# Expert stage: weights as the loaded operand of the first layer, its result on features

## The chip, the cores and the metric

The kernel runs on one core of a Trainium2 chip. The metric is device time in microseconds, the median of several executions; lower is better. One more execution was taken with the hardware profiler, and the rows below are from it.

## What is computed

One layer of a graph network (3125 nodes, 50000 edges, attention with 4 heads) is followed by a layer of 8 experts, of which each node takes 2. The change touches the experts alone:

```python
E, top_k = 8, 2                         # D = 1024, F = 512
top_v, top_i = jax.lax.top_k(gate_scores, top_k)
gate_probs = jax.nn.softmax(top_v, axis=-1)
comb = jnp.sum(jax.nn.one_hot(top_i, E) * gate_probs[..., None], axis=-2)
h = jax.nn.gelu(jnp.einsum('bsd,edf->ebsf', x, W1) + b1[:, None, None, :], approximate=False)
eo = jnp.einsum('ebsf,efd->ebsd', h, W2) + b2[:, None, None, :]
out = jnp.einsum('ebsd,bse->bsd', eo, comb)
```

## The kernel before

The kernel is written without a planner: each engine has its own program, and semaphores that are waited for by hand set the order. The stages follow each other in blocks: projection, edge terms, message sums, layer output with scores, routing, experts. The last begins some 1508 us after the start.

Routing sorts the 6250 pairs of node and expert into 56 tiles (`XTILES`) of 128 slots, each tile of one expert. For one tile `i` the stage does this:

- GpSimd gathers 128 rows of x (`gather`, two float16 parts of 1024 features each) into `xg`, one tile ahead. It also fetches the 128 output rows into `y` and puts them back after the sum (`fetch`, `put`).
- TensorE turns the 16 pieces of 128 x 128 (`turn`, L1869) into `tr_ps`, and ScalarE copies them to `xgT` (`take_x`, L1755), with features on partitions.
- `first` (L1802) multiplies by W1. Numbers are split into a high and a low float16 part, and three products (high by high, high by low, low by high) stand for one; so it is 8 k times 3 products. The loaded operand (LDWEIGHTS) is a piece of `xgT`, the streamed one is 512 columns of the weights `w_p`, and the sum `h_ps` has slots on partitions and 512 features in columns.
- VectorE takes the scale `WS` out and adds b1, which lies on every partition (`b1_b`, 2 MB), into `h_b` (L1735). ScalarE applies Gelu to `h_g` (L1763) and writes its high part (L1765), VectorE the low part (L1738).
- TensorE turns the 8 pieces of h (`turn_h`, L1828) into `ht_ps`, and ScalarE copies them to `hT` (L1771).
- `second` (L1817) multiplies `hT`, the loaded operand, by 512 columns of W2 in each of two halves (n = 0 and 1), 12 matmuls each, into `o_ps`. VectorE adds b2 (`take`, L1725) and the gated result to `y` (L1728).

TensorE's own order in the body of tile i is: `first(i)`, `second(i-1)` half 0, `turn(i+1)`, `second(i-1)` half 1, `turn_h(i)`. The body is written twice in a hardware loop, for the even and the odd tile; the first two and the last two tiles stand outside.

The weights of an expert (4 MB in float32) are loaded by SyncE (`load_weights`, L1377) and split by ScalarE (`high`, L1384) and VectorE (`low`, L1391) into one of three buffers of `w_p`. Which buffer `q` a tile uses is read at run time from a word per tile (`tile_word`, L1635), so the address of a piece of weights is computed by TensorE's sequencer:

```python
w = w_p[:, bass.ds(q, 1), b, k // per, (k % per) * FF:(k % per + 1) * FF].squeeze(1)
ins = pe.matmul(h_ps[:, :], xgT[:, p, a, k, :], w, start=(k == 0 and a == b), stop=(k == KD - 1 and a == 1))
```

Splitting is done in tiles that a flag in the word marks, half an expert in each. The b2 row of a tile's expert is spread over 128 partitions by a DMA of 512 KB that SyncE issues ahead of the weight loads in its body (L1670).

Of the kernel before, what the change touches and what calls it, by code (L numbers as in the profile page):

```python
# [33 lines left out]
F16 = mybir.dt.float16  # L34
# [4 lines left out]
P = 128  # L39
# [129 lines left out]
def program(nc, x, src, dst, W, att_src, att_dst, bias, Wp, sim, temp, W1, b1, W2, b2, out):  # L169
# [17 lines left out]
    def sbuf(c, name, shape, dt=F32):  # L187
        return c.enter_context(nc.sbuf_tensor(name, shape, dt))
# [6 lines left out]
    with ctx:  # L195
# [17 lines left out]
        scores = sbuf(ctx, "scores", [ROWS, BLOCKS, NX])  # L213
        tokT = sbuf(ctx, "token_of_slot", [P, XTILES], I32)
        gateT = sbuf(ctx, "gate_of_slot", [P, XTILES])


        x_i = sbuf(ctx, "tile_experts", [1, 5, XTILES], I32)
# [486 lines left out]
        with ExitStack() as c:  # L705
# [40 lines left out]
            with nc.Block() as block:  # L746
                @block.sync
                def _(sp):
                    def load(i, p):
                        if i >= 2:  # L750
                            sp.wait_ge(s_grp, GR * (i - 1))
                        for t, d in ((lo_b, lo_d), (dl_b, dloc_d)):
                            sp.dma_start(t[p], d[CHUNK * i:CHUNK * (i + 1), :].partition_broadcast(P)).then_inc(s_row[p], 16)

                    for i in range(1, 8):
                        load(i, i % 2)

                @block.vector
                def _(dve):
# [582 lines left out]


        expert_ctx = ExitStack()
        b1_b = sbuf(expert_ctx, "b1_b", [P, NX, FF])
        w_f = sbuf(expert_ctx, "w_f", [P, WPIECES, WCOLS])
        w_p = sbuf(expert_ctx, "w_p", [P, 3, 2, WPIECES, WCOLS], F16)
        s_b1, s_w, s_whi, s_wlo = sem("xp_b1"), sem("xp_w"), sem("xp_whi"), sem("xp_wlo")
        xi = sbuf(expert_ctx, "xi", [P, 4, 1], I32)


# [41 lines left out]
        with ExitStack() as c:  # L1393
# [48 lines left out]
            with nc.Block() as block:  # L1442
                @block.sync
                def _(sp):
                    sp.dma_start(tcol[:, 0:1], temp.partition_broadcast(ROWS)).then_inc(s_t, 16)
                    load_weights(sp, 0, w_f, s_w)
                    sp.dma_start(b1_b[:, :, :].rearrange("p e f -> p (e f)"), b1.rearrange("e f -> (e f)").partition_broadcast(P)).then_inc(s_b1, 16)
                    load_weights(sp, 1, second_f, s_w1)

                @block.gpsimd  # L1450
# [163 lines left out]


        with expert_ctx, ExitStack() as c:
            h_b = sbuf(c, "h_b", [P, FF])
            h_g = sbuf(c, "h_g", [P, FF])
            h_s = sbuf(c, "h_s", [P, 2, FF], F16)
            y = sbuf(c, "x_y", [P, 2, D])  # L1620
            b2_t = sbuf(c, "b2_t", [P, 2, D])
            tr_ps = c.enter_context(nc.psum_tensor("x_tr", [P, 2, KD, P], F16))
            ht_ps = c.enter_context(nc.psum_tensor("x_ht", [P, 2, KF, P], F16))
            h_ps = psum(c, "x_h", [P, FF])
            o_ps = psum(c, "x_o", [P, 2, D])
            s_c, s_xo = sem("xp_clear"), sem("xp_xo")
            s_y = [sem(f"xp_y{p}") for p in range(2)]
# [1 line left out]
            s_ob = sem("xp_ob")  # L1629
            s_st = [sem(f"xp_st{p}") for p in range(2)]  # L1630
            s_xT, s_h, s_hb, s_gel = sem("xp_xT"), sem("xp_h"), sem("xp_hb"), sem("xp_gelu")
            s_hi, s_lo, s_ht, s_hT, s_o, s_eo = sem("xp_hi"), sem("xp_lo"), sem("xp_ht"), sem("xp_hT"), sem("xp_o"), sem("xp_eo")

            def tile_value(eng, n, i, **bounds):
                return eng.value_load(x_i[:, n, i:i + 1] if isinstance(i, int) else x_i[:, n, bass.ds(i, 1)], **bounds)  # L1635
# [27 lines left out]
            with nc.Block() as block:  # L1663
                @block.sync
                def _(sp):
                    def body(i, j, p):
                        e, _, _, _, _, ahead = tile_word(sp, i)
                        if not early(i, 2):
                            wait_apart(sp, s_met, s_ob, i - 1)
                        sp.dma_start(b2_t[:, p, :], b2[bass.ds(e, 1), :].rearrange("a d -> (a d)").partition_broadcast(P)).then_inc(s_b2[p], 16)  # L1670
                        if early(i, 1):
                            sp.wait_ge(s_wlo, WPIECES)
                            load_weights(sp, 2, w_f, s_w)
                        else:
                            with sp.If(ahead == 1):
                                e_ago = tile_value(sp, 2, i, min_val=0, max_val=NX - 4)
                                sp.wait_ge(s_wlo, WPIECES * (e_ago + 3))
                                load_weights(sp, e_ago + 3, w_f, s_w)
                    steps(sp, XTILES, body)
# [37 lines left out]

                @block.vector
                def _(dve):
                    dve.wait_ge(s_b1, 16)  # L1720

                    def take(i, j, p):
                        dve.wait_ge(s_o, i + 1)
                        dve.wait_ge(s_b2[p], 16 * (j + 1))
# [4 lines left out]

                    def body(i, j, p):  # L1730
                        e, _, _, flag, flag_ago, _ = tile_word(dve, i)
                        dve.wait_ge(s_h, i + 1)
                        if not early(i, 1):
                            dve.wait_ge(s_gel, i)
                        dve.scalar_tensor_tensor(h_b[:, :], h_ps[:, :], 1.0 / WS, b1_b[:, bass.ds(e, 1), :].squeeze(1),  # L1735
                                                 ALU.mult, ALU.add).then_inc(s_hb, 1)
                        dve.wait_ge(s_hi, i + 1)
                        dve.tensor_tensor(h_s[:, 1, :], h_g[:, :], h_s[:, 0, :], ALU.subtract).then_inc(s_lo, 1)  # L1738
                        if not early(i, 1):
                            take(i - 1, j - 1 + p, 1 - p)  # L1740
                        if early(i, 1):
                            low(dve, range(WPIECES), 1, 1, second_f)
                        else:
                            split(dve, low, i, e, flag, flag_ago)
# [5 lines left out]
                def _(act):  # L1750
# [5 lines left out]

                    def body(i, j, p):
                        e, _, _, flag, flag_ago, _ = tile_word(act, i)
                        act.wait_ge(s_hb, i + 1)
                        if not early(i, 1):  # L1760
                            act.wait_ge(s_lo, i)
                            act.wait_ge(s_ht, i)
                        act.activation(h_g[:, :], h_b[:, :], ACT.Gelu).then_inc(s_gel, 1)  # L1763
                        act.wait_ge(s_gel, i + 1)
                        act.activation(h_s[:, 0, :], h_g[:, :], ACT.Copy).then_inc(s_hi, 1)  # L1765
                        if not (isinstance(i, int) and i == XTILES - 1):
                            take_x(i + 1, 1 - p)
                        act.wait_ge(s_ht, i + 1)
                        if not early(i, 2):
                            act.wait_ge(s_o, i - 1)  # L1770
                        act.activation(hT[:, p, :, :, :], ht_ps[:, :, :, :], ACT.Copy).then_inc(s_hT, 1)  # L1771
                        if early(i, 1):
                            act.wait_ge(s_w1, 32)
                            high(act, range(WPIECES), 1, second_f)
                        elif not (isinstance(i, int) and i == XTILES - 1):
                            act.wait_ge(s_o, i)
                            if early(i, 2):
                                act.wait_ge(s_wlo, 2 * WPIECES)
                            split(act, high_of, i, e, flag, flag_ago)
                    take_x(0, 0)  # L1780
                    steps(act, XTILES, body, tail=2)

                @block.tensor
                def _(pe):
# [6 lines left out]
                    def first(i, p):  # L1791
# [1 line left out]
                        e, q, q_ago, _, _, _ = tile_word(pe, i)  # L1793
                        pe.wait_ge(s_wlo, WPIECES * (e + 1))
                        pe.wait_ge(s_xT, i + 1)
                        if not early(i, 1):
                            pe.wait_ge(s_hb, i)
                        per = WCOLS // FF
                        for k in range(KD):
                            for a, b in ((0, 0), (0, 1), (1, 0)):  # L1800
                                w = w_p[:, bass.ds(q, 1), b, k // per, (k % per) * FF:(k % per + 1) * FF].squeeze(1)
                                ins = pe.matmul(h_ps[:, :], xgT[:, p, a, k, :], w, start=(k == 0 and a == b), stop=(k == KD - 1 and a == 1))  # L1802
                        ins.then_inc(s_h, 1)
                        return q_ago

                    def second(i, p, q, n):

                        if n == 0:
                            pe.wait_ge(s_hT, i + 1)
                            if not early(i, 2):  # L1810
                                pe.wait_ge(s_eo, i - 1)
                        per = WCOLS // D
# [6 lines left out]
                        if n == 1:  # L1819
                            ins.then_inc(s_o, 1)  # L1820

                    def turn_h(i):
                        pe.wait_ge(s_lo, i + 1)
                        if not early(i, 1):
                            pe.wait_ge(s_hT, i)
                        for part in range(2):
                            for f in range(KF):
                                ins = pe.transpose(ht_ps[:, part, f, :], h_s[:, part, f * P:(f + 1) * P], ident16[:, :])  # L1828
                        ins.then_inc(s_ht, 1)

                    def body(i, j, p):
                        q_ago = first(i, p)
                        if not early(i, 1):
# [2 lines left out]
                            turn(i + 1, 1 - p, 16 * (j + 1 + p))  # L1836
                        if not early(i, 1):
                            second(i - 1, 1 - p, q_ago, 1)
                        turn_h(i)
                    turn(0, 0, 16)  # L1840
                    steps(pe, XTILES, body, tail=2)
                    _, q, _, _, _, _ = tile_word(pe, XTILES - 1)
# [52 lines left out]
```

## Time and profile before

| what | value |
|---|---|
| median of 3 runs | 2212.48 us (2212.43 to 2216.13) |
| the profiled execution | 2210.0 us, its span 2208.0 us |
| TensorE matmuls, share of the span | 1908.1 us, 86% |
| VectorE, ScalarE, GpSimd | 1499.8, 1133.6, 871.4 us |
| mean granted TensorE clock | 0.931 of full |

A busy time is the union of an engine's instructions. A matmul's own duration holds its latency, so the distance of two starts says how fast a run goes, and the last one's duration has to be taken off. Loads of weights (PEld) run beside matmuls. Instructions of a sequencer, such as the computing of an address, have a q behind the engine's name and are not counted as busy.

### The profile page before, as it was taken

Reading aid. Unit: us, or ns where it says so; the run is one execution under the profiler, and the core shown is the slowest. Engines: PE = TensorE matmul, PEld = TensorE weight load, DVE = VectorE, ACT = ScalarE, POOL = GpSimd, SP = SyncE. Lnnn points to the kernel's source line nnn. Section 1 sums busy time; section 2 is a strip of 40 time slices with the busy share of each in tenths; the row PEclk is TensorE's granted clock in tenths of the full one; section 3 lists DMA queues with packets and bytes.
Section 4 is the critical chain, followed back from the end, with each engine's and each line's share of the span. In section 5 each row is a group of like instructions: output and inputs, shape, how many; then the busy total and the mean of one; then the engine's idle time right before and its main releaser. Section 6 shows DMA issues by size and latency. Waiting matters only on the chain. (4 is left out here: it accounts for less than half of the span.)

```text
span 2208.0 us, 53834 instructions
## 1 busy us (share of the span) xinstructions
PE 1908.1 (86%) x14846; PEld 1300.7 (59%) x14847; DVE 1499.8 (68%) x4361; ACT 1133.6 (51%) x2499; POOL 871.4 (39%) x1357
## 2 busy tenths in 40 slices
PE   6999967555899999999997688856999999999997
PEld 4666645553588887888786455533455454555553
DVE  7988858887777777777776899966444443453333
ACT  4444521110578887888786666635453443443332
POOL 1020019990366666666663111102333332332332
PEclk9999987557999999999999899977999999999999
DMA  7444534420599999999997777754655655655542
GB/s 278 129 148 143 182 109 165 166 82 1 179 355 354 345 364 356 348 357 356 347 359 281 206 218 220 223 192 179 238 204 194 240 189 205 234 167 168 176 156 69
DMA packets 136017, 490.18 MB, mean 222 GB/s; under 512 B 17250, under 2 KB 17458, under 8 KB 133760
## 3 DMA queue, kind: packets, MB, share of 16 engines
q0 software_dynamic: 99168, 347.42, 45.9%
q1 hardware_dynamic: 36768, 141.71, 17.9%
q8 instruction: 47, 0.77, 0.1%
q14 instruction: 34, 0.28, 0.0%
HBM read 419.17 MB, written 81.17 MB: 227 GB/s over the span
## 5 line engine op out<-in xcount | busy, mean ns | idle before, releaser
L1117 PE MATMUL main_ps<-rows,O 128*128 128x256 f16 x4992 | 574.6, 273 | 48.4 <-DVE acc L1053 29.3
L1100 ACT ACTIVATE O<-O,pk 128x128 f16<-128x128 f16 x1664 | 499.7, 387 | 122.2 <-DVE O L1070 120.0
L1117 PEld LDWEIGHTS main_ps<-rows,O 128*128 128x128 f16 x4992 | 464.1, 98 | 116.2 <-DVE acc L1053 34.4
L1039 POOL DMA_INDIRECT rows<-projected,idx x416 | 395.2, 950 | 196.7 <-issue 79.7
L1074 DVE TENSOR_SCALAR O<-O,pk 128x128 f16<-128x128 f16 x1664 | 320.3, 269 | 14.8
L1802 PE MATMUL x_h<-w_p,gram 128*128 x1344 | 303.8, 383 | 16.8 <-DVE w_p L1391 8.3
L1817 PE MATMUL x_o<-w_p,gram 128*128 x1344 | 308.0, 379 | 1.4 <-ACT gram L1771 1.4
L1851 PE MATMUL pj_ps<-gram,xsT 128*125 128x512 f16 x1200 | 270.1, 385 | 8.1 <-ACT xsT L400 4.1
L1802 PEld LDWEIGHTS x_h<-w_p,gram 128*128 128x128 f16 x1344 | 131.0, 99 | 166.9 <-issue 25.3
L1851 PEld LDWEIGHTS pj_ps<-gram,xsT 128*125 128x125 f16 x1200 | 163.4, 139 | 102.6 <-DVE gram L594 5.9
L1817 PEld LDWEIGHTS x_o<-w_p,gram 128*128 128x128 f16 x1344 | 129.2, 98 | 147.1 <-issue 1.6
L1700 POOL DMA_INDIRECT out_dram<-x_y,xi x56 | 57.5, 1026 | 347.7 <-DVE x_y L1728 339.6
L1763 ACT ACTIVATE h_g<-h_b 128x512 f32<-128x512 f32 x56 | 35.3, 630 | 297.7 <-DVE h_b L1735 297.7
L1725 DVE SCALAR_TENSOR_TENSOR x_o<-x_o,b_t 128x1024 f32<-128x1024 f32 x56 | 69.0, 1232 | 159.7 <-PE x_o L1817 120.6
L806 POOL TENSOR_SCALAR hi_oh<-iota_row,hiT 128x25 f32<-128x25 f32 x416 | 156.7, 436 | 19.8 <-DVE pick L778 8.6
L1860 PE MATMUL n_pj<-gram,PK 128*128 128x512 f16 (+3 forms) x900 | 153.4, 330 | 1.9 <-ACT PK L1313 1.9
L1070 DVE TENSOR_SCALAR O<-iota,pk 128x128 f16<-128x128 f16 x416 | 113.6, 273 | 59.0 <-PE small_ps L1122 31.2
L1755 ACT ACTIVATE gram<-x_tr 128x2048 f16<-128x2048 f16 x56 | 104.8, 1871 | 50.7 <-PE x_tr L1869 50.7
L1860 PEld LDWEIGHTS n_pj<-gram,PK 128*128 128x128 f16 x900 | 83.6, 99 | 68.7 <-issue 2.9
L1735 DVE SCALAR_TENSOR_TENSOR h_b<-x_h,b_b 128x512 f32<-128x512 f32 x56 | 38.7, 690 | 106.3 <-PE x_h L1802 103.0
L376 POOL DMA_DIRECT2D projected_f<-xp_f x25 | 13.2, 527 | 243.1 <-ACT xp_f L394 243.1
L816 ACT ACTIVATE d_p<-d_ps 128x64 f32 (+1 forms) x104 | 23.2, 223 | 154.7 <-PE d_ps L859 154.6
(348 smaller groups left out, 2600.7 us busy)
## 6 DMA issues: line engine op xcount, KB each, us to landing
w_f<-in_L_ffn_W_dram SPq DMA_DIRECT2D x14, 2048.0 KB, 13.9
b_t<-in_L_ffn_b_dram SPq DMA_DIRECT2D x56, 512.0 KB, 3.8
projected_f<-xp_f POOLq DMA_DIRECT2D x25, 500.0 KB, 3.7
projected<-xp POOLq DMA_DIRECT2D x25, 500.0 KB, 4.6
out_dram<-n_x POOLq DMA_DIRECT2D x25, 500.0 KB, 7.9
x_after_gnn_normed<-PK POOLq DMA_DIRECT2D x25, 500.0 KB, 4.4
xt<-in_x_dram SPq DMA_DIRECT2D x24, 512.0 KB, 3.4
n_own<-projected_f SPq DMA_DIRECT2D x24, 512.0 KB, 6.6
```

The source lines that it names most:

```text
L806: ins = pool.tensor_scalar(hi_oh[:, p, u, :], iota_row[:, 0:HI], hiT[:, v:v + 1], None, ALU.is_equal)
L1039: pool.indirect_dma_start(out=rows[:, 4 * p + k, :, :].rearrange("k n d -> k (n d)"), out_offset=None, in_=xp_d[:, :], in_offset=bass.Indi ...
L1070: dve.tensor_scalar(O[:, k, 0, :], iota16[:, :], pk[:, p, k, 0:1], None, ALU.is_equal).then_inc(s_oh, 1)
L1074: ins = dve.tensor_scalar(O[:, k, 1 + h, :], O[:, k, 0, :], pk[:, p, k, 1 + h:2 + h], None, ALU.mult)
L1100: ins = act.activation(O[:, k, 1 + HEADS + h, :], O[:, k, 0, :], ACT.Copy, scale=pk[:, p, k, w:w + 1])
L1117: pe.matmul(main_ps[:, h * C:(h + 1) * C], O[:, k, 1 + HEADS * a + h, :], rows[:, 4 * p + k, b, h * C:(h + 1) * C], start=first and h % 2 ...
L1725: dve.scalar_tensor_tensor(o_ps[:, p, :], o_ps[:, p, :], 1.0 / WS, b2_t[:, p, :], ALU.mult, ALU.add).then_inc(s_ob, 1)
L1755: act.activation(xgT[:, p, :, :, :], tr_ps[:, :, :, :], ACT.Copy).then_inc(s_xT, 1)
L1802: ins = pe.matmul(h_ps[:, :], xgT[:, p, a, k, :], w, start=(k == 0 and a == b), stop=(k == KD - 1 and a == 1))
L1817: ins = pe.matmul(o_ps[:, p, n * 512:(n + 1) * 512], hT[:, p, a, f, :], w, start=(f == 0 and a == b), stop=(f == KF - 1 and a == 1))
L1851: ins = pe.matmul(out, lhs[:, a, k, :], rhs[:, b, k, :], start=(k == 0 and a == b), stop=(k == last - 1 and a == 1))
L1860: ins = pe.matmul(out[:, cols], lhs[:, a, k, :], rhs[:, b, k, cols], start=(k == 0 and a == b), stop=True, skip_group_check=True)
```

## The change

The first layer's operands are exchanged: a piece of 128 x 128 of the weights is loaded, and the 128 slots of `xgT` are streamed. The result has features on partitions, so it lies as `second` needs it. Gelu takes scale and bias (now one number per partition, `b1T`, copied for the tile's expert into `b1_t`) and is applied in four pieces; the two parts are written straight to `hT`. The turns of h, their PSUM tile and their copy are dropped. `h_ps` gets two buffers. b1 is loaded in its turned form by SyncE during the edge stage, and the load of 2 MB is dropped. The b2 row is issued by ScalarE, between the high part and the copy of the next tile's x.

```diff
@@ edge stage, SyncE
                     for i in range(1, 8):
                         load(i, i % 2)
+                    with nc.allow_non_contiguous_dma("4096 numbers, once"):
+                        sp.dma_start(b1T[:, :, :].rearrange("p e f -> p (e f)"), b1.rearrange("e (f p) -> p (e f)", p=P)).then_inc(s_b1, 16)
@@ routing stage, SyncE
                     load_weights(sp, 0, w_f, s_w)
-                    sp.dma_start(b1_b[:, :, :].rearrange("p e f -> p (e f)"), b1.rearrange("e f -> (e f)").partition_broadcast(P)).then_inc(s_b1, 16)
                     load_weights(sp, 1, second_f, s_w1)
@@ expert stage, tiles
-            h_b = sbuf(c, "h_b", [P, FF])
-            h_g = sbuf(c, "h_g", [P, FF])
-            h_s = sbuf(c, "h_s", [P, 2, FF], F16)
+            b1_t = sbuf(c, "b1_t", [P, KF])
+            h_g = sbuf(c, "h_g", [P, KF, P])
-            ht_ps = c.enter_context(nc.psum_tensor("x_ht", [P, 2, KF, P], F16))
-            h_ps = psum(c, "x_h", [P, FF])
+            h_ps = psum(c, "x_h", [P, 2, FF])
@@ SyncE
-                        e, _, _, _, _, ahead = tile_word(sp, i)
-                        if not early(i, 2):
-                            wait_apart(sp, s_met, s_ob, i - 1)
-                        sp.dma_start(b2_t[:, p, :], b2[bass.ds(e, 1), :].rearrange("a d -> (a d)").partition_broadcast(P)).then_inc(s_b2[p], 16)
+                        ahead = tile_word(sp, i)[5]
@@ VectorE
-                    dve.wait_ge(s_b1, 16)
...
-                        dve.wait_ge(s_h, i + 1)
-                        if not early(i, 1):
-                            dve.wait_ge(s_gel, i)
-                        dve.scalar_tensor_tensor(h_b[:, :], h_ps[:, :], 1.0 / WS, b1_b[:, bass.ds(e, 1), :].squeeze(1),
-                                                 ALU.mult, ALU.add).then_inc(s_hb, 1)
                         dve.wait_ge(s_hi, i + 1)
-                        dve.tensor_tensor(h_s[:, 1, :], h_g[:, :], h_s[:, 0, :], ALU.subtract).then_inc(s_lo, 1)
+                        dve.tensor_tensor(hT[:, p, 1, :, :], h_g[:, :, :], hT[:, p, 0, :, :], ALU.subtract).then_inc(s_lo, 1)
@@ ScalarE
+                        if not early(i, 1):
+                            act.wait_ge(s_gel, i)
+                        act.activation(b1_t[:, :], b1T[:, bass.ds(e, 1), :].squeeze(1), ACT.Copy).then_inc(s_hb, 1)
+                        act.wait_ge(s_h, i + 1)
                         act.wait_ge(s_hb, i + 1)
                         if not early(i, 1):
                             act.wait_ge(s_lo, i)
-                            act.wait_ge(s_ht, i)
-                        act.activation(h_g[:, :], h_b[:, :], ACT.Gelu).then_inc(s_gel, 1)
+                        for f in range(KF):
+                            ins = act.activation(h_g[:, f, :], h_ps[:, p, f * P:(f + 1) * P], ACT.Gelu, bias=b1_t[:, f:f + 1], scale=1.0 / WS)
+                        ins.then_inc(s_gel, 1)
                         act.wait_ge(s_gel, i + 1)
-                        act.activation(h_s[:, 0, :], h_g[:, :], ACT.Copy).then_inc(s_hi, 1)
+                        if not early(i, 2):
+                            act.wait_ge(s_o, i - 1)
+                        act.activation(hT[:, p, 0, :, :], h_g[:, :, :], ACT.Copy).then_inc(s_hi, 1)
+                        if not early(i, 2):
+                            wait_apart(act, s_met, s_ob, i - 1)
+                        act.dma_start(b2_t[:, p, :], b2[bass.ds(e, 1), :].rearrange("a d -> (a d)").partition_broadcast(P)).then_inc(s_b2[p], 16)
                         if not (isinstance(i, int) and i == XTILES - 1):
                             take_x(i + 1, 1 - p)
-                        act.wait_ge(s_ht, i + 1)
-                        if not early(i, 2):
-                            act.wait_ge(s_o, i - 1)
-                        act.activation(hT[:, p, :, :, :], ht_ps[:, :, :, :], ACT.Copy).then_inc(s_hT, 1)
@@ TensorE, first
-                        if not early(i, 1):
-                            pe.wait_ge(s_hb, i)
+                        if not early(i, 2):
+                            pe.wait_ge(s_gel, i - 1)
                         per = WCOLS // FF
-                        for k in range(KD):
-                            for a, b in ((0, 0), (0, 1), (1, 0)):
-                                w = w_p[:, bass.ds(q, 1), b, k // per, (k % per) * FF:(k % per + 1) * FF].squeeze(1)
-                                ins = pe.matmul(h_ps[:, :], xgT[:, p, a, k, :], w, start=(k == 0 and a == b), stop=(k == KD - 1 and a == 1))
+                        for f in range(KF):
+                            for k in range(KD):
+                                at_col = (k % per) * FF + f * P
+                                for a, b in ((0, 0), (0, 1), (1, 0)):
+                                    w = w_p[:, bass.ds(q, 1), b, k // per, at_col:at_col + P].squeeze(1)
+                                    ins = pe.matmul(h_ps[:, p, f * P:(f + 1) * P], w, xgT[:, p, a, k, :], start=(k == 0 and a == b), stop=(k == KD - 1 and a == 1))
@@ TensorE, second
-                            pe.wait_ge(s_hT, i + 1)
+                            pe.wait_ge(s_lo, i + 1)
@@ TensorE, body
-                        turn_h(i)
```

## Rows read from the trace of the kernel before

**Rows 1.** The page, engines: busy time, share of the span, instructions.

```profile
PE 1908.1 (86%) x14846; PEld 1300.7 (59%) x14847; DVE 1499.8 (68%) x4361; ACT 1133.6 (51%) x2499; POOL 871.4 (39%) x1357
```

**Rows 2.** Windows, expert stage: length, busy time of each engine, granted clock, DMA share, GB/s.

```profile
2000.00:2100.00 100.00, 100.00 (x624) 51.87 (x622) 34.41 (x35) 36.19 (x34) 28.30 (x41) 1.00 0.51 170
```

**Rows 3.** Timeline of an undisturbed tile: start, us, engine, line, operation, count, idle before.

```profile
1999.77 1.06 PE L1869 MATMUL x_tr<-ident,gram 128*128 128x128 f16 x16
2000.66 2.75 PE L1817 MATMUL x_o<-w_p,gram 128*128 x12
2000.86 1.88 ACT L1755 ACTIVATE gram<-x_tr 128x2048 f16<-128x2048 f16 x1 [1.28 <-PE x_tr L1869]
2003.25 0.61 PE L1828 MATMUL x_ht<-ident,h_s 128*128 128x128 f16 x8
2003.70 5.34 PE L1802 MATMUL x_h<-w_p,gram 128*128 x24
...
2015.40 0.81 PE L1802 MATMUL x_h<-w_p,gram 128*128 x3
```

**Rows 4.** Timeline: `first` of tiles 0, 3 and 55, and the last `second`.

```profile
1517.71 7.05 PE L1802 MATMUL x_h<-w_p,gram 128*128 x24 [8.28 <-DVE w_p L1391]
...
1559.94 2.33 PE L1802 MATMUL x_h<-w_p,gram 128*128 x10 [0.70 <-ACT gram L1755]
...
2179.20 5.34 PE L1802 MATMUL x_h<-w_p,gram 128*128 x24
...
2191.58 3.63 PE L1817 MATMUL x_o<-w_p,gram 128*128 x16 [1.41 <-ACT gram L1771]
```

**Rows 5.** Line of `first`, whole run: count, ns min/median/max, first and last start.

```profile
L1802 PE MATMUL x_h<-w_p,gram x1344: 379/379/634, 1517.7 to 2184.2; 128*128 x192
L1802 PEldq FUSED_REGOPS  x896: 46/46/51, 1517.6 to 2180.5; - x180
```

**Rows 6.** Line of `first` in the window 2002.9 to 2004.95 of one tile.

```profile
L1802 PEldq FUSED_REGOPS  x16: 46/46/46, 2003.0 to 2004.9; - x16
...
L1802 PE MATMUL x_h<-w_p,gram x6: 379/379/379, 2003.7 to 2004.8; 128*128 x6
```

**Rows 7.** Another tile: lines of `first` (1786.05 to 1788.1) and `second` (to 1790.8).

```profile
L1802 PEldq FUSED_REGOPS  x16: 46/46/46, 1786.1 to 1788.0; - x16
...
L1817 PEldq FUSED_REGOPS  x8: 46/46/60, 1788.4 to 1790.3; - x8
```

**Rows 8.** Short matmuls: scores of the stage before (timeline, then its tile) and turns.

```profile
1363.56 1.18 PE L1851 MATMUL n_sc<-Msim,PK 128*128 128x96 f16 x24
...
L1851 PEld LDWEIGHTS n_sc<-Msim,PK x600: 97/98/151, 1231.7 to 1459.5; 128*128 128x128 f16 x150
L1851 PE MATMUL n_sc<-Msim,PK x600: 206/206/287, 1231.8 to 1459.5; 128*128 128x96 f16 x150
...
L1869 PE MATMUL x_tr<-ident,gram x896: 216/219/230, 1508.4 to 2176.1; 128*128 128x128 f16 x180
```

**Rows 9.** ScalarE groups by shape: busy us, mean ns, idle before.

```profile
L1771 ACT ACTIVATE gram<-x_ht 128x1024 f16<-128x1024 f16 x56 | 57.3, 1023 | 50.7 <-PE x_ht L1828 50.2
...
L1763 ACT ACTIVATE h_g<-h_b 128x512 f32<-128x512 f32 x56 | 35.3, 630 | 297.7 <-DVE h_b L1735 297.7
...
L735 ACT ACTIVATE gram<-d_ps 128x128 f16<-128x128 f32 x9 | 2.3, 276 | 16.7 <-PE d_ps L1851 16.7
```

**Rows 10.** SyncE's line of the b2 row: ns min/median/max.

```profile
L1670 SPq DMA_DIRECT2D b_t<-in_L_ffn_b_dram x56: 337/338/1552, 1509.0 to 2180.6; - x56
```

**Rows 11.** GB/s in 40 slices of 440 to 500 us; the 2 MB load; routing's end.

```profile
GB/s 435 435 337 5 0 0 0 0 0 0 11 151 399 373 435 426 453 36 0 0 0 0 0 0 0 0 0 0 0 0 0 5 0 0 0 0 0 0 0 0
...
b_b<-in_L_ffn_b_dram SPq DMA_DIRECT2D x1, 2048.0 KB, 19.2
...
1507.61 0.22 DVE L1595 COPY gate_of_slot<-gate_ps 128x56 f32<-128x56 f32 x1 [1.13 <-PE gate_ps L1612]
```

**Rows 12.** Windows of other stages: columns as in the second group.

```profile
400.00:450.00 50.00, 29.18 (x372) 26.36 (x372) 42.70 (x67) 6.85 (x31) 46.61 (x124) 0.50 0.37 148
1300.00:1400.00 100.00, 85.08 (x804) 55.44 (x805) 95.39 (x206) 62.92 (x87) 11.49 (x22) 1.00 0.75 220
```

More of the change, by code:

```diff
@@ L215, in program @@
         gateT = sbuf(ctx, "gate_of_slot", [P, XTILES])
+        b1T = sbuf(ctx, "b1_turned", [P, NX, KF])
+        s_b1 = sem("xp_b1")
         x_i = sbuf(ctx, "tile_experts", [1, 5, XTILES], I32)
@@ L1344, in program @@
         expert_ctx = ExitStack()
-        b1_b = sbuf(expert_ctx, "b1_b", [P, NX, FF])
         w_f = sbuf(expert_ctx, "w_f", [P, WPIECES, WCOLS])
         w_p = sbuf(expert_ctx, "w_p", [P, 3, 2, WPIECES, WCOLS], F16)
-        s_b1, s_w, s_whi, s_wlo = sem("xp_b1"), sem("xp_w"), sem("xp_whi"), sem("xp_wlo")
+        s_w, s_whi, s_wlo = sem("xp_w"), sem("xp_whi"), sem("xp_wlo")
         xi = sbuf(expert_ctx, "xi", [P, 4, 1], I32)
@@ L1631, in program @@
             s_xT, s_h, s_hb, s_gel = sem("xp_xT"), sem("xp_h"), sem("xp_hb"), sem("xp_gelu")
-            s_hi, s_lo, s_ht, s_hT, s_o, s_eo = sem("xp_hi"), sem("xp_lo"), sem("xp_ht"), sem("xp_hT"), sem("xp_o"), sem("xp_eo")
+            s_hi, s_lo, s_o, s_eo = sem("xp_hi"), sem("xp_lo"), sem("xp_o"), sem("xp_eo")
             def tile_value(eng, n, i, **bounds):
@@ L1779, in body @@
                             split(act, high_of, i, e, flag, flag_ago)
+                    act.wait_ge(s_b1, 16)
                     take_x(0, 0)
@@ L1820, in second @@
                             ins.then_inc(s_o, 1)
[L1822 to L1829, printed above, removed]
                     def body(i, j, p):
```

## The prediction, made before the change was run

> **What bounds the kernel now.** I read the page first: TensorE is busy for 86% of the span [rows 1], and the change lies in the expert stage, the last 690 us. There the windows show TensorE busy for 100.00 of 100 us at the full granted clock, VectorE and ScalarE for about a third [rows 2]. So of this stage I need TensorE's own order, and the timeline gives it: in an undisturbed tile `first` begins at 2003.70 and the next at 2015.40, a period of 11.70 us [rows 3]. That is matmul after matmul. A run of 24 matmuls of 512 columns takes 5.34 us of which the last one's own 0.379 is latency, so one starts every (5.34 - 0.379)/23 = 0.2157 us [rows 3, 5]; the 16 turns start every (1.06 - 0.219)/15 = 0.056 us [rows 3, 8]. 48 x 0.2157 + 24 x 0.056 = 10.35 + 1.34 = 11.70: nothing is left for waiting. Over the stage, tile 3 begins at 1559.94 and tile 55 at 2179.20, 11.909 us per tile over 52 tiles [rows 4]; the 0.21 above 11.70 are tiles in which new weights are split, where VectorE and ScalarE come late. The three tiles of the start take 42.2 us.
>
> The second thing to see is TensorE's sequencer, which feeds the queue that the array works from. The line of `first` has 896 address computations (FUSED_REGOPS), 16 a tile for 24 matmuls [rows 5]: the streamed weights lie at a place that depends on the tile's buffer q, and each of the 16 different slices (8 k, high and low; the third product of a k uses the first one's slice again) gets its address computed once. In one tile these 16 start between 2003.0 and 2004.9, so one takes 1.9/15 = 0.127 us, though it is busy for 0.046 only [rows 6]. This is its own pace and not the array's: when the sixteenth is issued, the array has started 6 of the 24 matmuls [rows 6]. Another tile shows the same 1.9 us [rows 7]. Matmuls without such an address go faster through the same queue: 24 of 96 columns, each with its load, start every (1.18 - 0.206)/23 = 0.042 us [rows 8]. Today 16 x 0.127 = 2.0 us of issue lie under 5.2 us of matmuls, and nobody sees them.
>
> **What it removes.** The 8 turns of h and their copies. On the array 8 x 0.056 = 0.45 us per tile; the ScalarE copy of h (57.3 us in 56) and VectorE's bias addition fall off engines that are two thirds idle [rows 2, 9]. In the last tile the wait of 1.41 us for the copy goes [rows 4].
>
> **What it adds to TensorE.** `first` becomes 96 matmuls of 128 columns in place of 24 of 512. On the array that is nearly neutral: 96 x 0.056 = 5.38 against 24 x 0.2157 = 5.18 us, the pace taken from the turns, which are pairs of a 128-column load and 128 streamed columns just like these [rows 8]. For the sequencer it is not neutral. The slice of weights that is loaded now differs by f as well: 4 x 16 = 64 addresses a tile instead of 16, in the same pattern (two addresses to three matmuls). 64 x 0.127 = 8.13 us of issue against 5.38 us of array work, so the array waits for its sequencer. No row shows a computed address on the loaded operand; all 896 serve the streamed one. The bounds are none at all (0) and one for each matmul (96 x 0.127 = 12.2 us). I take 64, because the count of 16 for 24 follows the different slices exactly, and the loop keeps that pattern.
>
> Can the sequencer work ahead during the 512-column matmuls? Only if it is let through to `first`. Its wait for xgT stands in its own order: the copy of the turned x ends at 2000.86 + 1.88 = 2002.74 and the first address follows at 2003.0, though the array is then still busy with `second` [rows 3, 6]. So each tile is one chain, which I add up from one first address to the next:
> - 64 addresses: 8.13
> - from the last of them to the first address of `second`, 1788.0 to 1788.4 less the slot already counted: 0.27 [rows 7]
> - that address to its matmul, 1517.6 to 1517.71: 0.10 [rows 4, 5]
> - the first half of `second`, 12 x 0.2157: 2.59
> - 16 turns of the next x: 0.90
> - end of the last turn (0.163 after its slot) and start of the copy (0.03 after that): 0.20 [rows 3]
> - the copy on ScalarE: 1.88 [rows 3]
> - its end to the next address: 0.26 [rows 3, 6]
>
> The sum is 14.33 us. The other half of `second` (2.59 us) lies under the copy and its waits and no longer counts. Against 11.909 that is +2.42 us, and 52 x 2.42 = +125.9 us.
>
> The ends of the stage: the first three intervals, which now hold 9 us of weight splitting by VectorE and a half clock, become about 13.5 + 2 x 14.3 = 42.1, so 0 (bounds -3 to +4, as the lower clock falls on them or not). At the end, from the start of the last `first` to the start of the last `second` it is 12.38 us now [rows 4] and 8.13 + 0.37 + 5.18 = 13.68 then: +1.3.
>
> **ScalarE and VectorE.** ScalarE gets four Gelus of 128 columns instead of one of 512. A PSUM copy of that size takes 0.276 us, the Gelu now 0.630 [rows 9]: 1.10 for 0.63, with a small copy of the bias under `first`. It also issues the b2 row: 0.338 us on SyncE's queue, 1.55 at the longest [rows 10]. Queued behind that issue is the copy of the turned x, which is on the chain. From the end of `first` ScalarE needs about 1.10 + 0.63 + 0.34 and 0.2 of waits, 2.3 us, and the turns end 4.06 us after it: 1.8 us of cover, enough even for the longest issue. Each us beyond it would cost 52 us in all. The wait ahead of the issue (for the b2 sum two tiles earlier) is met a tile before. SyncE is left with the weight loads alone. I price all this at nothing.
>
> **The bias loads.** b1 as 4096 single numbers goes out after the last one-hot load; from about 467 us that stretch has no traffic left, up to 500 [rows 11], and its reader waits at 1508 only: 0. The 2 MB broadcast that is dropped landed 19.2 us after issue between two weight loads. If the first weights land earlier, ScalarE's chain to gate_ps ends earlier, but what waits for that has only 1.13 us to win [rows 11]: bounds -1.1 to 0, I take 0.
>
> **A rule against a row.** At 0.056 us a pair I rely on the turns. The Trainium skill ("TensorE: Matmul & The Clock Gate", section "Back-to-back issue gap") puts a sustained stream of load and matmul at N=128 at about 81 ns each, its isolated gap at 56. By 81 ns the array alone would need 96 x 0.081 = 7.8 us in `first`, an estimate from that page, and 13.9 a tile with free addresses: about 2317 us. The turns of this trace keep 56 ns in runs of 16.
>
> **The rivals.**
> 1. Loads not hidden. A load is 0.098 us busy [rows 8]; if loads of 128 columns can't overlap over long runs, `first` takes 96 x 0.098 = 9.41 us and the array's tile 9.41 + 5.18 + 0.90 = 15.49: 52 x 3.58 = +186, +2 at the end, +3 at the start, 2403 us. Against it stand the 0.056 and 0.042 paces. It is the mechanism behind the rule above.
> 2. The addresses are free, so it is faster. If the slices of one q share an address, or a loaded operand needs none, the array decides: 5.38 + 5.18 + 0.90 = 11.45 a tile (the chain over the copy is then 5.38 + 2.59 + 0.90 + 0.20 + 1.88 + 0.26 = 11.21, just under it). 52 x 0.46 = -24, -2 at the end: 2187 us. It decides from a slot of (11.909 - 6.20)/64 = 0.089 us downwards, or from 45 addresses a tile at 0.127. For it: no row shows the new case. Against it: 16 slices, 16 addresses, today.
> 3. One address for each matmul: 12.2 + 6.20 = 18.4 us a tile, about 2565 us. Against it: the third product of each k shares today.
>
> The clock is at its full level now, and it was at that level in a stretch with 85.08 of 100 us busy and pauses in each block; it was at half in one with 29.18 of 50 [rows 12]. TensorE would be busy for well over 80% of the new tile by the same count, so I leave the clock alone.
>
> **How the numbers follow.** 2210.0 us is the profiled execution (span 2208.0 and 2.0 around it); 2210.0 + 125.9 + 1.3 = 2337. The median of the runs, 2212.48, lies 2.5 above it, so I predict 2340. The rivals' times above hold that 2.5. Forecast 0.72 (its own range 2320 to 2375, from slots of 0.124 to 0.135 and 0.2 us of the chain), rival 1 0.07, rival 2 0.13, rival 3 0.05, mixtures near the old time 0.03. The range runs to rival 1 above, and to 2300 below, where a slot would be 0.115; rivals 2 and 3 stay out. Within 0.2% (4.4 us, about what a measurement can tell): 0.02; faster 0.13, slower 0.85.
>
> **What would show it.** 64 address computations a tile on the line of `first`, about 8 us from first to last; matmuls of `first` 0.085 us apart while turns keep 0.056; a tile period near 14.3 us without the differences that weight splitting makes now; short gaps of the array between `first` and `second`; the first address 0.26 us behind the copy of x. A tile of 11.5 us would show that addresses cost nothing; matmuls 0.098 apart, with the sequencer far ahead, rival 1; a copy of x that starts later than 0.3 us after the turns, that ScalarE is late.

## The result and the profile after

The changed kernel takes 2345.65 us (median of 8 runs, 2342.01 to 2349.93), against 2213.34 us for the kernel before in the same session: 1.0598 times as long, 95% interval 1.0581 to 1.0615. The forecast was 2340 us, slower. The profiled execution's span is 2342.6 us, 134.6 more than before.

First the page of the changed kernel: engines, then groups of instructions (busy us, mean ns, idle before).

```profile
PE 2047.7 (87%) x18430; PEld 1519.5 (65%) x18431; DVE 1459.8 (62%) x4305; ACT 1117.5 (48%) x2667; POOL 874.3 (37%) x1357
...
L1801 PE MATMUL x_h<-gram,w_p 128*128 128x128 f16 x5376 | 463.0, 225 | 11.4 <-DVE w_p L1394 8.3
...
L1816 PE MATMUL x_o<-w_p,gram 128*128 x1344 | 308.3, 379 | 8.2 <-issue 4.3
```

TensorE's busy share went up from 86 to 87% [rows 1] while the kernel became 6% slower. The busy time of the first layer, now on L1801, is 463.0 us where it was 303.8, for the same products; the second layer's is unchanged at 308. A window in the middle of the stage says the same (columns as in the second group of rows of before):

```profile
2000.00:2100.00 100.00, 98.94 (x938) 68.47 (x937) 31.49 (x25) 34.16 (x53) 29.41 (x34) 1.00 0.40 137
```

98.94 of 100 us busy at the full granted clock, where it was 100.00 [rows 2]. Nothing here shows a stall: matmuls that start 0.085 us apart and last 0.22 us each with their latency overlap into one solid bar. One has to look at the distance of starts, so at the timeline of two tiles (start, us, engine, line):

```profile
2002.96 1.06 PE L1858 MATMUL x_tr<-ident,gram 128*128 128x128 f16 x16
2003.86 2.75 PE L1816 MATMUL x_o<-w_p,gram 128*128 x12
2004.06 1.88 ACT L1745 ACTIVATE gram<-x_tr 128x2048 f16<-128x2048 f16 x1 [2.01 <-PE x_tr L1858]
2006.45 8.29 PE L1801 MATMUL x_h<-gram,w_p 128*128 128x128 f16 x96
2014.77 1.14 ACT L1757 ACTIVATE h_g<-x_h,b_t 128x128 f32<-128x128 f32 x4 [6.42 <-PE x_h L1801]
2014.88 2.76 PE L1816 MATMUL x_o<-w_p,gram 128*128 x12
2016.23 0.34 ACTq L1765 DMA_DIRECT2D b_t<-in_L_ffn_b_dram  x1
2017.48 1.06 PE L1858 MATMUL x_tr<-ident,gram 128*128 128x128 f16 x16
2018.57 1.88 ACT L1745 ACTIVATE gram<-x_tr 128x2048 f16<-128x2048 f16 x1 [1.92 <-PE x_tr L1858]
2020.96 8.19 PE L1801 MATMUL x_h<-gram,w_p 128*128 128x128 f16 x96
```

`first` takes 8.29 us for 96 matmuls where 24 took 5.34 [rows 3], and a tile takes 2020.96 - 2006.45 = 14.51 us where it took 11.70. The turns still start 0.056 us apart ((1.06 - 0.219)/15). What feeds `first` stands on its line, here in the window 2006.0 to 2014.9 (count, ns min/median/max, first and last start):

```profile
L1801 PE MATMUL x_h<-gram,w_p x96: 219/227/228, 2006.4 to 2014.5; 128*128 128x128 f16 x96
L1801 PEldq FUSED_REGOPS  x64: 46/46/46, 2006.3 to 2014.3; - x64
...
L1816 PEldq FUSED_REGOPS  x16: 46/46/60, 2014.8 to 2018.2; - x16
```

(The last line is from the window 2014 to 2020.5 of `second`'s line.) 64 address computations in 8.0 us, 0.127 us each as before [rows 6], and the last matmul follows the last address by 0.2 us: array and sequencer go in step, where before the sequencer had issued sixteen addresses while the array had started 6 matmuls.

Where the 134.6 us are: tile 3 begins at 1557.52 and tile 55 at 2310.59 [rows 4 for before]:

```profile
1557.52 2.59 PE L1801 MATMUL x_h<-gram,w_p 128*128 128x128 f16 x30
...
2310.59 8.52 PE L1801 MATMUL x_h<-gram,w_p 128*128 128x128 f16 x96
2319.27 10.53 PE L1816 MATMUL x_o<-w_p,gram 128*128 x48 [0.15 <-issue]
```

(2310.59 - 1557.52)/52 = 14.482 us a tile against 11.909, so 52 x 2.573 = 133.8. The three intervals before them are 42.0 us against 42.2. From the start of the last `first` to the end of the span it is 2342.6 - 2310.6 = 32.0 against 2208.0 - 2179.2 = 28.8: +3.2. The stage begins 2.2 us earlier. In sum 133.8 - 0.2 + 3.2 - 2.2 = 134.6.

### The profile page after: what moved, and what is told of

The parts are those of the page before. It is cut to its first block and busy times, and to the rows that moved or that the text cites. A ratio compares the mean times of both kernels' runs of the same rounds, so it can differ in the third digit from the quotient of the medians.

```text
span 2342.6 us, 63613 instructions
## 1 busy us (share of the span) xinstructions
PE 2047.7 (87%) x18430; PEld 1519.5 (65%) x18431; DVE 1459.8 (62%) x4305; ACT 1117.5 (48%) x2667; POOL 874.3 (37%) x1357
## 5 line engine op out<-in xcount | busy, mean ns | idle before, releaser
L1801 PE MATMUL x_h<-gram,w_p 128*128 128x128 f16 x5376 | 463.0, 225 | 11.4 <-DVE w_p L1394 8.3
L1801 PEld LDWEIGHTS x_h<-gram,w_p 128*128 x5376 | 376.9, 97 | 106.0 <-issue 19.1
L1697 POOL DMA_INDIRECT out_dram<-x_y,xi x56 | 68.3, 1220 | 477.3 <-DVE x_y L1723 466.3
L1728 DVE TENSOR_TENSOR gram<-h_g,gram 128x512 f16<-128x512 f32 x56 | 38.8, 693 | 321.2 <-ACT gram L1762 321.1
L1757 ACT ACTIVATE h_g<-x_h,b_t 128x128 f32<-128x128 f32 x224 | 63.8, 368 | 325.7 <-PE x_h L1801 325.7
```

The costliest lines, as they stand in the source:

```text
L1801: ins = pe.matmul(h_ps[:, p, f * P:(f + 1) * P], w, xgT[:, p, a, k, :], start=(k == 0 and a == b), stop=(k == KD - 1 and a == 1))
```

## The experiments

The theory: TensorE's sequencer computes an address for each different slice of weights, 0.127 us apiece, and it can't begin with a tile before the turned x is copied; so 64 addresses stand on the path of each tile. The rivals: the exchange itself (a computed address on the loaded operand, or loads of 128 columns that don't hide), or the array rather than the sequencer as the limit.

### The old operands, cut finer: four pieces

The kernel before, with each matmul of the first layer cut into four.

```diff
-                        for k in range(KD):
-                            for a, b in ((0, 0), (0, 1), (1, 0)):
-                                w = w_p[:, bass.ds(q, 1), b, k // per, (k % per) * FF:(k % per + 1) * FF].squeeze(1)
-                                ins = pe.matmul(h_ps[:, :], xgT[:, p, a, k, :], w, ...)
+                        cols = FF // 4
+                        for f in range(4):
+                            for k in range(KD):
+                                at_col = (k % per) * FF + f * cols
+                                for a, b in ((0, 0), (0, 1), (1, 0)):
+                                    w = w_p[:, bass.ds(q, 1), b, k // per, at_col:at_col + cols].squeeze(1)
+                                    ins = pe.matmul(h_ps[:, f * cols:(f + 1) * cols], xgT[:, p, a, k, :], w, ...)
```

> The kernel before, with its operands as they were (x loaded, weights streamed), but each matmul of the first layer cut into four of 128 columns: 96 matmuls, 64 computed addresses a tile, turns of h kept. If the addresses set the pace: 64 x 0.1285 = 8.2 us of issue in the first layer, a tile of 14.3 to 14.6 us, 2330 to 2350 us, like the changed kernel although nothing is exchanged. If it is the exchange (weights as the loaded operand) that costs, the array needs only 5.38 in place of 5.18 us: a tile of 11.9 to 12.1, 2215 to 2230 us. If 128-column pairs can't hide their loads at 0.098 us each: a tile near 15.5, about 2400 us.

Measured: 2344.19 us, 1.0605 times the kernel before (1.0587 to 1.0623), the changed kernel's time almost to the us. The address line of the whole run, 64 for each of 56 tiles, and the timeline of a tile:

```profile
L1805 PEldq FUSED_REGOPS  x3584: 46/46/51, 1515.0 to 2317.5; - x200
...
2006.51 0.61 PE L1831 MATMUL x_ht<-ident,h_s 128*128 128x128 f16 x8
2006.96 7.73 PE L1805 MATMUL x_h<-w_p,gram 128*128 x96
2014.84 2.76 PE L1820 MATMUL x_o<-w_p,gram 128*128 x12
...
2021.36 2.81 PE L1805 MATMUL x_h<-w_p,gram 128*128 x38
```

A tile is 2021.36 - 2006.96 = 14.40 us, with x loaded and weights streamed as before, and with the turns of h. The exchange with its savings makes no difference to the time that can be told here (1.0605 against 1.0598); the number of addresses does. The turns of h cost nothing here, since they lie under the sequencer's lead (its `first` begins 0.5 us later and is shorter by as much).

### Two pieces

The same with `FF // 2`: 32 addresses, 48 matmuls.

> The kernel before, each matmul of the first layer cut into two of 256 columns: 48 matmuls, 32 computed addresses a tile. If the addresses cost only where the sequencer is slower than the array: 32 x 0.1285 = 4.1 us lie under 5.2 us of matmuls, so a tile of 11.7 to 12.0 us and 2210 to 2222 us. If each address beyond the 16 costs its share wherever it stands (133 us for 48 of them): a third of that for 16, about 2257 us.

Measured: 2212.61 us, ratio 1.0012 (1.0002 to 1.0022).

```profile
2099.32 5.40 PE L1805 MATMUL x_h<-w_p,gram 128*128 x48
...
2111.08 5.40 PE L1805 MATMUL x_h<-w_p,gram 128*128 x48
```

A tile of 11.76 us against 11.70; (5.40 - 0.273)/47 = 0.109 us is the array's pace for 256 columns. The 0.06 us are the array's own (48 x 0.109 = 5.24 us where 24 x 0.2157 = 5.18), and 52 x 0.06 = 3 us is what the medians differ by. (The mean over 52 tiles of this one execution is 12.05 us against 11.91, with longer waits where weights are split; its stage began 4.9 us earlier. Single executions don't settle such amounts.) So sixteen more addresses cost next to nothing, and 48 more cost 134.5 us (the run before). The cost is not proportional to their number: it begins somewhere between 32 and 64, and by the sums the issue of 32 (32 x 0.127 = 4.1 us) still lies under the matmuls that cover it (5.2 us), while that of 64 (8.1 us) does not.

### No addresses

The changed kernel with `first` written out for each weight buffer, behind a branch; `products(n)` holds the old loops with the number n in place of the computed q. `second` keeps its addresses.

```diff
...
-                                    w = w_p[:, bass.ds(q, 1), b, k // per, at_col:at_col + P].squeeze(1)
+                        with pe.If(q == 0):
+                            products(0)
+                        with pe.Else():
+                            with pe.If(q == 1):
+                                products(1)
+                            with pe.Else():
+                                products(2)
```

> The changed kernel, with the first layer written out three times, once for each weight buffer, and a branch on the buffer's number: no computed address in it, the same 96 matmuls with the same loads. If the addresses set the pace: matmuls 0.056 us apart, 5.4 us for the first layer, a tile of 11.5 to 11.8 us (the branch adds 0.2 to 0.5 us ahead of the first load), 2180 to 2205 us, faster than both kernels. If the loads of weights set it: matmuls stay 0.085 apart and the time stays at 2335 to 2355 us. If fetching three times the code costs: a tile above 12 us with gaps at the branch.

Measured: 2207.41 us, ratio 0.9988 (0.9976 to 0.9999), 2 us above the expected range. The array did what was expected:

```profile
2008.81 5.52 PE L1801 MATMUL x_h<-gram,w_p 128*128 128x128 f16 x96
...
2020.24 3.96 PE L1801 MATMUL x_h<-gram,w_p 128*128 128x128 f16 x68
```

11.43 us in this tile, and (5.52 - 0.219)/95 = 0.056 us per matmul with 96 loads, each of another piece than the one before it: what the changed kernel takes over this one (1.0598 against 0.9988, some 135 us) were the addresses. The loss against the expectation is in the code. The branch's line for the whole run, the same line from 1570 to 2155 us, then a place where it bites:

```profile
L1804 PEldq COMPARE_BRANCH  x77: 66/207/5962, 1510.5 to 2169.9; - x77
...
L1804 PEldq COMPARE_BRANCH  x67: 66/180/208, 1574.6 to 2146.6; - x67
```

```profile
1555.21 5.52 PE L1801 MATMUL x_h<-gram,w_p 128*128 128x128 f16 x96
1566.03 5.30 PE L1824 MATMUL x_o<-w_p,gram 128*128 x12 [5.30 <-issue]
```

The longest branch takes 5.962 us; TensorE then has nothing for 5.30 us, and the 12 matmuls after the hole take 5.30 us in place of 2.75, at a granted clock of 0.50 (1.2 GHz). Five branches take 1.0 us or more. Four stand behind `first` in tiles 0 to 3, where the program jumps for the first time over the copies for the other buffers; the fifth stands ahead of the last tile, whose code lies behind the loop. That they wait for code is in the DMA records: each of the five ends 1.3 to 1.4 us after a packet of 16 KB has landed on the queue named "instruction", which moved 17 of them in this stage (9 in the changed kernel, 5 in the kernel before) and none between 1571 and 2158 us. Not every first use waits: the copies for the second and the third buffer are first entered at tiles 7 and 14, by branches of at most 0.21 us, like all others of that stretch. In other tiles the branch stands behind the wait for x and lengthens them to 11.55 to 11.78.

### Turns ahead of the second layer

```diff
                         q_ago = first(i, p)
-                        if not early(i, 1):
-                            second(i - 1, 1 - p, q_ago, 0)
                         if not (isinstance(i, int) and i == XTILES - 1):
                             turn(i + 1, 1 - p, 16 * (j + 1 + p))
+                        if not early(i, 1):
+                            second(i - 1, 1 - p, q_ago, 0)
```

> The changed kernel, with the turns of the next x moved ahead of both halves of the second layer. If the chain runs over the sequencer's wait for the copy of x: the copy ends some 2 us before the array is through with the second layer, the sequencer works ahead as far as the queue lets it (some 16 matmuls, 11 addresses, 1.4 to 2 us), and a tile takes 12.6 to 13.2 us, 2250 to 2285 us. If the array itself were the limit (8.2 us in the first layer whatever the sequencer does): 8.2 + 5.2 + 0.9 = 14.3 us a tile and about 2340 us, no change.

Measured: 2265.91 us, ratio 1.0248 (1.0231 to 1.0266), 80 us below the changed kernel.

```profile
2002.27 6.94 PE L1801 MATMUL x_h<-gram,w_p 128*128 128x128 f16 x96
2009.15 1.05 PE L1858 MATMUL x_tr<-ident,gram 128*128 128x128 f16 x16
2010.04 5.34 PE L1816 MATMUL x_o<-w_p,gram 128*128 x24
2015.22 6.94 PE L1801 MATMUL x_h<-gram,w_p 128*128 128x128 f16 x96
```

12.95 us a tile. `first` has become 6.94 us long with the same instructions: the sequencer is let through to it while the array is still in `second`, and its lead is spent first. So the array was not the limit, and the place of the wait for x decides how much of the issue is hidden. 64 addresses are still more than the array can cover.

### The b2 row back on SyncE

The changed kernel, with the DMA of the b2 row and its wait in SyncE's body again.

> The changed kernel, with the b2 row issued by SyncE again, as before the change. If ScalarE's 0.34 us of issue ahead of the copy of x is covered (it waits 2 us for the turns there): no change, 2338 to 2352 us. If it lies on the chain: 52 x 0.34 = 18 us less, about 2327 us.

Measured: 2345.49 us, ratio 1.0607 (1.0591 to 1.0623), the changed kernel's time; a tile is 14.48 us here too. ScalarE's issue is covered, as the timeline of the changed kernel shows: it ends at 2016.57, and the copy starts at 2018.57, when the turns are done.

### The copy of x shared

The changed kernel, with the high part copied by ScalarE and the low part by VectorE, under a semaphore of its own.

```diff
-                        act.activation(xgT[:, p, :, :, :], tr_ps[:, :, :, :], ACT.Copy).then_inc(s_xT, 1)
+                        act.activation(xgT[:, p, 0, :, :], tr_ps[:, 0, :, :], ACT.Copy).then_inc(s_xT, 1)
...
+                        dve.tensor_copy(xgT[:, p, 1, :, :], tr_ps[:, 1, :, :]).then_inc(s_xT2, 1)
```

> The changed kernel, with the copy of the turned x shared: ScalarE takes the high part (1024 columns, about 1.0 us in place of 1.88), VectorE the low part at the same time. If that copy stands on the chain of every tile, between the turns and the first address: 0.7 to 0.9 us less a tile, 13.6 to 13.8 us, 2298 to 2312 us. If the sequencer's wait is covered as in the kernel before: no change, 2338 to 2352 us.

Measured: 2300.93 us, ratio 1.0403 (1.0387 to 1.0419), 45 us below the changed kernel.

```profile
2018.45 1.02 ACT L1755 ACTIVATE gram<-x_tr 128x1024 f16<-128x1024 f16 x1 [1.92 <-PE x_tr L1870]
2018.45 0.69 DVE L1730 COPY gram<-x_tr 128x1024 f16<-128x1024 f16 x1 [1.20 <-PE x_tr L1870]
2020.84 7.34 PE L1813 MATMUL x_h<-gram,w_p 128*128 128x128 f16 x96
```

The copy is 1.88 - 1.02 = 0.86 us shorter, and so is the tile: 13.63 us over 52 tiles against 14.48. What is taken from this copy comes back in full, so it stands on the chain of every tile.

### A version that beats both

The branch only in the two tiles of the hardware loop, and ahead of the wait for x; tiles 0 and 55 have known buffers (0 and 1), tiles 1 and 54 keep computed addresses.

```diff
+                        def products(n):
+                            pe.wait_ge(s_xT, i + 1)
...
+                        if isinstance(i, int):
+                            products({0: 0, XTILES - 1: (NX - 1) % 3}.get(i, q))
+                        else:
+                            with pe.If(q == 0):
+                                products(0)
...
```

> The branch on the weight buffer once more, in the two tiles of the hardware loop alone, and ahead of the wait for the copy of x; of the four tiles outside the loop the first and the last have a known buffer, and two keep computed addresses. If the 20 us that the first branch version lost at its start are the fetching of code at first use, and its 0.1 to 0.3 us a tile the branch behind the wait: 11.43 us in most tiles, 2178 to 2198 us, faster than both kernels by over 0.5%. If branches cost what they cost wherever they stand: 2200 to 2210 us.

Measured: 2199.26 us, ratio 0.9941 (0.9927 to 0.9954), 1 us above the expected range; faster than the kernel before by 0.6%.

```profile
2096.92 5.52 PE L1803 MATMUL x_h<-gram,w_p 128*128 128x128 f16 x96
2102.28 2.75 PE L1829 MATMUL x_o<-w_p,gram 128*128 x12
2104.87 1.06 PE L1871 MATMUL x_tr<-ident,gram 128*128 128x128 f16 x16
2105.76 2.75 PE L1829 MATMUL x_o<-w_p,gram 128*128 x12
2108.35 5.52 PE L1803 MATMUL x_h<-gram,w_p 128*128 128x128 f16 x96
```

11.43 us in 44 of the 55 intervals, matmul after matmul. Two branches still wait for code, the jumps behind `first` in the loop's first round (tiles 2 and 3): 2.289 and 6.600 us, the second with a tile of 19.5 us. In four tiles TensorE waits 0.5 to 2.4 us for the gathered rows of x, 5.7 us in all.

```profile
L1809 PEldq COMPARE_BRANCH  x71: 66/179/6600, 1541.3 to 2140.9; - x71
```

### Branch and shared copy together

> Both: the branch ahead of the wait, and the copy of the turned x shared by ScalarE and VectorE. If the array is the bound once addresses are gone (5.38 + 5.18 + 0.90 = 11.45 us a tile, its matmuls back to back): the same as with the branch alone within 5 us. If the copy is still on the chain there: 0.2 us a tile or more less, 10 us or more below the branch alone.

Measured: 2202.58 us, ratio 0.9949 (0.9936 to 0.9963). No better than the branch alone, with the same 11.43 us a tile: without addresses the array is the bound, and the copy is hidden.

## Why the prediction came out as it did

What bounded the kernel before, and what the change adds: shown. The changed kernel has 64 addresses a tile in the old pattern, at the old pace. That the loaded operand's address costs the same as the streamed one's, which no row of before showed, is shown by the four-piece run: 14.40 us a tile with the one, 14.43 to 14.52 with the other.

The chain of a tile was added up to 14.33 us; it is 14.48, and the sum of 52 tiles 133.8 us for the forecast 125.9. By its terms (means over tiles 5 to 53 of the changed kernel): first to last address and from there to the first address of `second` 8.09 + 0.42 us where 8.13 + 0.27 was forecast; that address to its matmul 0.12 for 0.10; half of `second`, turns and the end of the last turn 3.69 for 3.69; the copy 1.88 for 1.88; the copy to the next address 0.28 for 0.26. The miss of 0.15 is in the first term for the most part: the rows give starts to 0.1 us only, and the 16 addresses of a run are 0.1285 us apart.

The end of the stage was mis-sized: +1.3 forecast, +3.2 measured. The part that was worked out, to the start of the last `second`, is 13.86 us (2319.27 + 24 x 0.2157 - 2310.59) against 12.38, +1.5 for +1.3. The other 1.7 were not in the sum: without the turns of h the last two tiles end close together, and VectorE then waits 1.91 us for output rows that have to be put back and fetched again. It goes with the dropped turns: from the start of the last `second` to the end of the span it is 16.4 us in the kernel before and in the four- and two-piece runs, which keep them, and 18.0 to 18.2 in every run without them.

```profile
2332.98 1.28 DVE L1723 SCALAR_TENSOR_TENSOR x_y<-x_o,gate_of_slot,x_y 128x1024 f32<-128x1024 f32 x1 [1.91 <-DMA x_y<-out_dram,xi]
```

The start of the stage, 42.0 us for three tiles, came as forecast (42.1). That the stage begins 2.2 us earlier was not forecast, and isn't the dropped load's doing: ScalarE's wait for the first weights is 5.09 us where it was 5.21 (the stretch from there to gate_ps is the same to 0.1 us). The difference lies in the message sums (616.3 against 619.3 us from the first to the last matmul into `main_ps`), which no edit touches; in the runs of the experiments they take 616.3 to 619.0, with either form of `first`, so this is spread and not a gain. It also flatters the forecast: in the profiled executions 127.2 us more were forecast and 134.6 came, and without this luck it would have been 136.8.

ScalarE at nothing: right. The four Gelus take 1.14 us (forecast 1.10), and moving the b2 row back changes no time. The bias load at nothing: right; its 16 KB land after 10.8 us as some 4100 small packets, in the stretch without traffic.

The rivals. Loads that don't hide: fallen, since 96 loads, each of another piece than the last, go 0.056 us apart once no address is computed. The Trainium skill ("TensorE: Matmul & The Clock Gate", section "Back-to-back issue gap") has about 81 ns per load and matmul at N=128 in a sustained stream. These runs do not agree: they measure 56 in runs of 96 without addresses, and the 85 of the changed kernel came with the addresses and went with them. Free addresses: fallen; but that rival's price was right for the case without them, 11.45 us a tile forecast, 11.43 measured. Its total of 2187 us was not reached by the branch (2199): above 11.43 us a tile, 8.0 us stand in the tile that waits for code, 3.3 in tile 54 with its addresses and 6.4 in the four tiles that wait for gathered rows. One address per matmul: fallen, 64 for 96. The threshold given with the second rival, 45 addresses a tile, lies between the two runs that enclose it: 32 cost 3 us, 64 cost 134.5 us.

What stays open: why an address holds the sequencer for 0.1285 us, when its record is 0.046 us long. No run took the two apart.

## What to carry to other kernels

Where an address depends on a value read at run time, each different slice costs the sequencer a fixed time (here 0.128 us, with matmuls of 128, 256 and 512 columns alike); count slices per tile, and compare their issue with the matmuls that are to cover it. Here cutting matmuls finer was all but free while the issue was covered, and beyond that the sequencer set the pace. Busy shares don't show it: look at the distance of starts and at where the sequencer waits. If there are only a few values, writing the code out for each behind a branch removes the addresses; put the branch ahead of the wait, and expect a few us where the program first jumps over the copies.

## What the hardware showed beyond expectation

A branch that has to wait for its code held TensorE's sequencer for 1.0 to 6.6 us: nine times in the three branch runs, each time until 1.3 to 1.5 us after a packet of 16 KB had landed on the queue "instruction". All other branches of these lines took 0.06 to 0.33 us, among them the first ones into copies that had not run yet. VectorE copied 1024 columns of float16 out of PSUM in 0.69 us, where ScalarE takes 1.02.
